# Two attention layers on one core: late weights behind batch 1's tokens, batch 0 split on two engines, maxima a slot later, layer 1's halves in their transposes' slot

## What was changed

Four things move. The loads of `W_out` and of layer 1's weights are issued 16 slots later, behind batch 1's tokens; the split of the weights of layer 0 is spread over three slots. Batch 0's tokens are split on ScalarE (`first_x_hi`) and VectorE (`first_x_lo`) where GpSimd did it; the other batches stay on GpSimd. The row maxima and the transposes of their shifts (`MAX`, `SHIFT`) stand one slot later. In layer 1 the high half is copied earlier in its slot on ScalarE, and the low half is subtracted in the same slot on VectorE, where it stood in the next one (`E1_LO`) ahead of most other work.

```diff
-MAX = (-8, 1, H)
-SHIFT = (-4, 4, NG)
+MAX = (-7, 1, H)
+SHIFT = (-3, 4, NG)
...
-E1_LO = (31, 1, QT)
...
-MODULATION, FIRST_WEIGHTS, LAST_WEIGHTS = -33, -33, -30
+MODULATION, WEIGHTS = -33, {-33: (0,), -31: (1,), -29: (2, 3)}
...
# sync (loads)
                 sp.dma_start(gk_bc[:], g_k.partition_broadcast(P)).then_inc(s_gains, 16)
+
+            def load_late_weights():
                 sp.dma_start(w_out_in[:], W_out.rearrange("(c p) n -> p c n", p=P)).then_inc(s_wout, 16)
...
                 if s == FIRST:
                     load_weights()
+                if s == FIRST + H:
+                    load_late_weights()
...
# gpsimd
                 for n, _k in due(s, *X_SPLIT):
-                    x_split(n)
+                    if n > 0:
+                        x_split(n)
...
# scalar
+            def first_x_hi():
+                act.wait_ge(a_xnT, 4)
+                a.activation(xn_hi[:], xn_T[:], ACT.Copy).then_inc(s_xhi, 1)
...
-                if s == FIRST_WEIGHTS:
-                    weights_hi(0)
-                    weights_hi(1)
-                if s == LAST_WEIGHTS:
-                    weights_hi(2)
-                    weights_hi(3)
+                for c in WEIGHTS.get(s, ()):
+                    weights_hi(c)
...
                 for b, g in due(s, *O_RECIP):
                     o_reciprocal(b, g)
+                for l, q in due(s, *E1_T):
+                    e1_hi_out(l, q)
                 for n, j in due(s, *X_T):
                     modulate(n, j)
+                if s == X_SPLIT[0]:
+                    first_x_hi()
...
                 for l, _k in due(s, *HEAD1):
                     head1_out(l)
-                for l, q in due(s, *E1_T):
-                    e1_hi_out(l, q)
...
# vector
+            def first_x_lo():
+                dve.wait_ge(s_xhi, 1)
+                v.tensor_tensor(xn_lo[:], xn_T[:], f32(xn_hi[:]), ALU.subtract).then_inc(s_xlo, 1)
...
                 if s == MODULATION:
                     all_modulations()
-                    for c in range(KC):
-                        weights_lo(c)
+                for c in WEIGHTS.get(s, ()):
+                    weights_lo(c)
+                if s == X_SPLIT[0]:
+                    first_x_lo()
...
                 for b, g in due(s, *SHIFT):
                     shift_out(b, g)
-                for l, q in due(s, *E1_LO):
-                    e1_lo_out(l, q)
...
                 for b, g in due_parts(s, O_NORM):
                     o_norm(b, g)
+                for l, q in due(s, *E1_T):
+                    e1_lo_out(l, q)
```

More of the change, by code:

```diff
@@ L233, in build @@
         v_recip1 = sem("v_recip1")
-        g_xhi, g_xlo, g_kgain, g_nt, g_y, g_olo, g_xn, g_x, g_pad0, g_pad, g_norm1 = map(
-            sem, ["g_xhi", "g_xlo", "g_kgain", "g_nt", "g_y", "g_olo", "g_xn", "g_x", "g_pad0", "g_pad", "g_norm1"])
+        s_xhi, s_xlo = sem("s_xhi"), sem("s_xlo")
+        g_kgain, g_nt, g_y, g_olo, g_xn, g_x, g_pad0, g_pad, g_norm1 = map(
+            sem, ["g_kgain", "g_nt", "g_y", "g_olo", "g_xn", "g_x", "g_pad0", "g_pad", "g_norm1"])
         block = ctx.enter_context(nc.Block())
@@ L381, in x_split @@
                 wait(pool, p_qkv, at(n, 6, 0))
-                g_.tensor_scalar(xn_hi[:], xn_T[:], 1.0, 0.0, ALU.mult, ALU.add).then_inc(g_xhi, 1)
-                pool.wait_ge(g_xhi, at(n, 1, 1))
-                g_.tensor_tensor(xn_lo[:], xn_T[:], f32(xn_hi[:]), ALU.subtract).then_inc(g_xlo, 1)
+                g_.tensor_scalar(xn_hi[:], xn_T[:], 1.0, 0.0, ALU.mult, ALU.add).then_inc(s_xhi, 1)
+                pool.wait_ge(s_xhi, at(n, 1, 1))
+                g_.tensor_tensor(xn_lo[:], xn_T[:], f32(xn_hi[:]), ALU.subtract).then_inc(s_xlo, 1)
             def k_gain(f, t):
@@ L461, in x_squares @@
                 wait(act, g_x, at(n, 2, 0))
-                wait(act, g_xlo, at(n, 1, 0))
+                wait(act, s_xlo, at(n, 1, 0))
                 wait(act, v_ms, at(n - 1, 4, 0))
@@ L492, in qk_square @@
                 if j < 2:
-                    act.wait_ge(g_xlo, at(f, 1, 1))
+                    act.wait_ge(s_xlo, at(f, 1, 1))
                 else:
@@ L849, in qk_product @@
                     use("ab"[j % 2], a_raw, at(f, 4, j + 1))
-                    pe.wait_ge(g_xlo, at(f, 1, 1))
+                    pe.wait_ge(s_xlo, at(f, 1, 1))
                 t, k = j // 2, j % 2
```

## The computation

```python
# x: (8, 256, 512), cond: (8, 512); 16 heads of 32
def layer0(x, emb, ...):
    scale, shift = split(emb @ W_emb + b_emb, 2)
    xn = rms_norm(x, g_norm) * (1 + scale) + shift
    q, k, v = heads(xn @ W_qkv)
    q, k = rms_norm(q, g_q), rms_norm(k, g_k)
    attn = softmax(q @ k.T * 32 ** -0.5)
    o = attn @ v                              # (8, 256, 512)
    return o + o @ W_out
def layer1(x, mask, Wq, Wk, Wv, Wo):          # tokens are the 512 columns, 256 features
    xt = x.T
    q, k, v = xt @ Wq[1], xt @ Wk[1], xt @ Wv[1]      # 16 wide
    scores = q @ k.T * 16 ** -0.5
    scores = scores * mask[None, :] + (1 - mask[None, :]) * -1e30
    head = (softmax(scores) * mask[:, None]) @ v
    return (tile(head, 16) @ Wo).T
x = x + layer0(x, cond, ...)
x = x + layer1(x, cond, ...)
```

## Where the time went without the edit

| | |
|---|---|
| time, median of 3 runs | 525.34 us (524.68 to 526.05) |
| the profiled execution's own time | 526.15 us, with a span of 524.1 us |
| TensorE (PE) busy | 444.2 us, 85% |
| VectorE (DVE) busy | 293.0 us, 56% |
| ScalarE (ACT) busy | 289.6 us, 55% |
| GpSimd (POOL) busy | 173.5 us, 33% |

### Its profile

One profiled execution on the slowest core, in us unless ns is written; L12 is line 12 of the kernel. 1 busy time (PEld: TensorE's weight loads), 2 busy tenths in 40 slices (PEclk: granted clock), 3 DMA queues, 4 the chain that ended last, 5 costly groups with the idle time before them and its releaser, 6 DMA issues.

```text
span 524.1 us, 8857 instructions
## 1 busy us (share of the span) xinstructions
PE 444.2 (85%) x2877; PEld 316.6 (60%) x2877; DVE 293.0 (56%) x568; ACT 289.6 (55%) x646; POOL 173.5 (33%) x347
## 2 busy tenths in 40 slices
PE   5479597799999899989998999899989887986654
PEld 1157476467767676767676766777677555644322
DVE  0534266845557655865576557655765576444341
ACT  2525544465568666765677566754764645365240
POOL 2266544134424442444235423540351012113020
PEclk9778998889999999999999999999999978977956
DMA  7960943633663356335534553346335755030011
GB/s 309 257 82 6 287 90 102 203 79 113 191 177 85 90 167 172 90 106 167 173 87 106 162 168 93 101 115 189 101 77 140 218 132 122 0 102 2 0 40 40
DMA packets 39796, 64.77 MB, mean 124 GB/s; under 512 B 5172, under 2 KB 22848, under 8 KB 39752
## 3 DMA queue, kind: packets, MB, share of 16 engines
q1 hardware_dynamic: 39752, 64.22, 43.9%
HBM read 43.10 MB, written 20.97 MB: 122 GB/s over the span
## 4 chain that ended last, share of the span: by engine, by line
PE 56%; issue 13%; DVE 13%; DMA 6%; SPq 5%; ACT 3%; POOL 2%; DVEq 0%; ACTq 0%; POOLq 0%
PE ps_b L835 13%; PE ps_a L835 12%; PE ps_o L919 10%; PE ps_max L891 4%; PE ps_logit L905 3%; PE ps_d L929 3%; DMA x_in<-in_x_dram 2%; DMA qk_stack<-heads_dram 2%; PE ps_d L950 2%; DVE e_lo L743 2%; PE ps_c L944 2%; DVE e L737 2%; DVE maxima L683 2%; SPq L261 2%; DVE x L753 1%
## 5 line engine op out<-in xcount | busy, mean ns | idle before, releaser
L683 DVE TENSOR_REDUCE maxima<-ps_max 128x2 f32<-128x512 f32 x128 | 88.3, 690 | 135.2 <-PE ps_max L891 134.8
L519 ACT ACTIVATE e<-ps_logit 128x512 f32<-128x512 f32 x128 | 76.3, 596 | 101.7 <-PE ps_logit L905 100.2
L406 POOL TENSOR_TENSOR o_lo<-o_n,o_hi 128x256 fp32r<-128x256 f32 x32 | 24.4, 763 | 167.1 <-ACT o_hi L533 167.1
L891 PEld LDWEIGHTS ps_max<-qk_stack 96*128 96x128 f32 x256 | 48.0, 193 | 23.2 <-issue 7.1
L891 PE MATMUL ps_max<-qk_stack 96*128 96x256 f32 x256 | 53.6, 291 | 9.8 <-DMA qk_stack<-heads_dram 9.8
L905 PE MATMUL ps_logit<-qk_stack 97*128 97x256 f32 x256 | 56.5, 303 | 1.9 <-ACT e L519 1.9
L835 PE MATMUL ps_a<-wqkv_hi,xn_hi 128*128 128x512 f32 x96 | 43.1, 448 | 8.8 <-issue 4.8
L418 POOL TENSOR_SCALAR e<-e,sum,cond_T 128x512 f32<-128x512 f32 x32 | 24.5, 767 | 63.3 <-DVE sum L749 63.3
L905 PEld LDWEIGHTS ps_logit<-qk_stack 97*128 97x128 f32 x256 | 40.6, 195 | 5.4 <-ACT e L519 3.2
L950 PE MATMUL ps_d<-ident_r,e 128*128 128x128 f32 x128 | 22.9, 307 | 23.5 <-DVE e_lo L743 23.5
L835 PE MATMUL ps_b<-wqkv_hi,xn_hi 128*128 128x512 f32 x96 | 41.6, 433 | 0.0
(11 more groups left out here) (139 smaller groups left out, 988.0 us busy)
## 6 DMA issues: line engine op xcount, KB each, us to landing
heads_dram<-heads_T SPq DMA_DIRECT2D x32, 512.0 KB, 4.1
qk_stack<-heads_dram SPq DMA_DIRECT2D x128, 128.0 KB, 4.0
qk_stack<-heads_dram SPq DMA_DIRECT2D x32, 256.0 KB, 3.5
x_in<-in_x_dram SPq DMA_DIRECT2D x8, 512.0 KB, 3.9
x<-in_x_dram SPq DMA_DIRECT2D x8, 512.0 KB, 3.6
out_dram<-x SPq DMA_DIRECT2D x8, 512.0 KB, 2.8
w_qkv_in<-in_L_cond_W_qkv_dram SPq DMA_DIRECT2D x4, 768.0 KB, 10.3
w_emb_in<-in_L_cond_W_emb_dram SPq DMA_DIRECT2D x4, 512.0 KB, 5.6
```

Of the source, the lines that this page charges most:

```text
L406: g_.tensor_tensor(o_lo[:, g], o_n[g % 2][:], f32(o_hi[:, g]), ALU.subtract).then_inc(g_olo, 1)
L519: a.activation(e[h % (2 * G)][:].rearrange("p t n -> p (t n)"), ps_logit[:], ACT.Exp).then_inc(a_e, 1)
L683: v.tensor_reduce(maxima[:, h // G, :, h % G], ps_max[h % 2][:].rearrange("p (t n) -> p t n", t=NT), AX.X, ALU.max).then_inc(v_max, 1)
L891: ins = mm(ps_max[h % 2][:, t * N:(t + 1) * N], q_stack[0:SHIFT_ROW, h, t * P:(t + 1) * P], k_stack[0:SHIFT_ROW, h, :], start=True, stop=True)
```

## A guess before measuring

At the start one core's TensorE waits on loads, ScalarE and VectorE; later it is itself the limit. 525.3 - 6.5 - 5 - 10 = 503.8, with a little back as new waits: 505 us, range 495 to 516.

## Measured

The edit saved 4.7% of the run time.

The changed kernel takes 500.03 us (median of 4 runs, 499.86 to 501.86); the kernel before took 525.01 us (median of 4) beside it. The ratio is 0.9533, with a 95% interval of 0.9502 to 0.9564: 25 us faster, in the range given. The span of the profiled execution went from 524.1 to 497.8 us.

A forecast was written before the change was run, and what follows sets the result against it.

The forecast's parts named there:

- The start: Start of the kernel: late weights behind batch 1's tokens and batch 0's split off GpSimd save 6.5 us.
- The maxima: Stacked rows' loads: one slot more before their first reader saves half of TensorE's 9.8 us wait, 5 us.
- Layer 1's halves: Layer 1's transposes: both halves in their own slot mostly free the bank in time; 10 us of 23.5 saved.
- The argument that some of this comes back: Layer 1: the halves now stand ahead of other work on both engines, so 10 us taken; no separate size.
- the forecast of the slower side: Layer 1: ScalarE and VectorE stand still until transposes end; 41 us lost against 21.5 gained, about 545 us; slower: 0.05.

## Review

### Why the prediction was right, and which term was mis-sized

The forecast was 505 us in a range of 495 to 516; 500.03 us were measured, 25 us below the kernel before where about 20 were forecast. The largest single part of the gain is the row maxima and their shifts standing one slot later: put back alone they cost 12.6 us (512.61), and done alone in the kernel before they gained 9.9 us (515.68 against 525.62).

- **The start** (batch 1's tokens ahead of the late weights, batch 0's split on two engines): 6.5 us were forecast, from 3.73 us of TensorE's wait behind ScalarE, some 2 of slow matmuls after it and about 1 of the split, which add up to 6.7. With the late weights put back alone the kernel took 504.39 us, with the split (and the order of the weights' split) put back alone 502.34, so 4.4 and 2.3 us by the medians, 6.7 together; the second is within its uncertainty. The load was put too high and the split, by the medians, too low, so that the sum came out is in part luck. The mechanism was right: with the late weights back in front TensorE stopped again for 3.46 us behind ScalarE, and the first matmul after it took 0.80 us. The first copy-out gained 7.0 us by the load's move, but the first row maximum only 5.6, and 4.2 were left from the second on: the changed kernel's TensorE then stood 2.71 us for the first stacked rows and went on at the lower clock (0.54 from 55 to 58 us), while with the late weights back it went on at the higher one. Where the other 1.4 us went was not followed up.
- **The maxima**: this is the term that was mis-sized, 5 us forecast against 9.9 to 12.6. The step that failed was to take half of TensorE's total wait for the stacked rows (q and k on their way back from DRAM), 9.8 us, as the gain. In the changed kernel that wait is still 6.5 us, so it fell by 3.3. What counts is what stands behind the wait in TensorE's order: the third group's rows land at 71.8 us with or without the slot, but with the slot the first head's logits have already run at 67.96 us, and without it they run at 72.35, after the stop. The delay grew to 10.5 us by batch 1's first head over further such stops, and after them the clock fell: from 89 to 109 us it was granted 0.83 in the mean without the slot and 1.00 with it. Of these 10.5 us TensorE stood 5.8 (13.6 against 7.7 us not busy from 46 us on) and lost 4.7 on nearly the same matmuls at the lower clock (59.8 against 55.1 us busy). A slot more again, two in all, took the wait for the rows to 1.3 us and the time to 497.71.
- **Layer 1's halves**: 10 us were forecast and 8.2 measured; with them put back alone the kernel took 508.23 us. The wait for the low half is 8.7 instead of 23.8 us; 7.6 of the 8.7 come after 395 us, near the end, where the forecast had some of it stay. The argument that some of this comes back, because the halves now stand ahead of other work, was right and can be named: TensorE's wait for the scaled q and k before layer 0's head transposes rose from 1.3 to 7.8 us. That is the forecast of the slower side, that both engines stand still in order, in a small form: 6.5 us in place of 41.
- **The sum**: undone one at a time the four parts cost 8.2, 12.6, 4.4 and 2.3 us, 27.5 together, against 25.0 for all at once. They nearly add; the difference was not followed up.

### What to carry to other kernels

In a pipeline whose engines run in order, price a wait not by its length but by what stands behind it: a step that waits for a transfer should stand behind all work that is ready, and one slot of slack can be worth more than the wait that it takes away (9.9 us gained in the kernel before, where the wait fell by 6.0). When a step is moved into the slot of its producer, look for what it now stands ahead of: here a freed 15.1 us of wait cost a new one of 6.5. Loads needed late belong behind the next tile's input if an engine takes that input in order ahead of something urgent.

### What the runs showed of the hardware that was not expected

Behind stops of TensorE at the start the granted clock was at its lower level, and a matmul of 512 columns took 0.63 us in place of 0.39: behind stops of 3.91 and 1.96 us in the kernel before (0.50 from 64 to 66 and from 82 to 84 us), and of 2.71 us in the changed kernel. The length of the stop alone does not tell: with the late weights put back, TensorE went on at 1.00 behind a stop of 2.20 us. The kernel before shows such falls until about 108 us, the changed kernel none between 58 and 399 us. The Trainium skill, "TensorE: Matmul & The Clock Gate", Part 1, puts it that "the default state is throttled, and activity releases the throttle"; the traces here agree.

With batch 0's split on GpSimd, its subtraction took 3.92 us and the two of VectorE beside it 5.57 together (2.34 and 5.50 in the kernel before); with the split on VectorE itself the same two took 3.43 and the split's 1.23. The Trainium skill, "SBUF — State Buffer", section "SBUF: two separate sides", says that a VectorE operation with two inputs in SBUF and a GpSimd operation that reads SBUF share a port pair as an exclusive lock; these durations fit that.
